# A Mamba2, cross-attention and quantised feed-forward layer: GpSimd's order of splits and query sums, the place of the second one-hot table, and a last layer norm computed by VectorE and ScalarE together

## The chip, the cores and the metric

The kernel runs on one core of one Trainium2 chip. The metric is device time of one launch in microseconds (us). The core's engines are TensorE (PE; its weight loads are PEld), VectorE (DVE), ScalarE (ACT), GpSimd (POOL) and SyncE (SP), which issues the DMAs. Each has its own instruction stream, and they wait for each other on counting semaphores.

## The reference, cut to what matters

```python
x = _layernorm(x + mamba2(x, ...))          # 2 x 256 tokens of 512; no part of this stage is changed
x = _layernorm(x + xattn(x, ctx, ...))
x = _layernorm(x + ffn(x, ...))             # the last layer norm

def _layernorm(x, eps=1e-05):
    m = jnp.mean(x, axis=-1, keepdims=True); v = jnp.var(x, axis=-1, keepdims=True)
    return (x - m) / jnp.sqrt(v + eps)

def xattn(text, features, Wq_w, Wq_b, Wk_w, Wk_b, fn_w, qn_w, kn_w):
    features_n = rmsnorm(features, fn_w)
    Q = rmsnorm(jnp.einsum('btd,fd->btf', text, Wq_w) + Wq_b, qn_w)      # needs the mean of Q*Q
    K = rmsnorm(jnp.einsum('bsd,fd->bsf', features_n, Wk_w) + Wk_b, kn_w)
    attn = softmax(jnp.einsum('btf,bsf->bts', Q, K) / sqrt(512))
    return jnp.einsum('bts,bsf->btf', attn, features_n)

def ffn(x, qweight_gu, qzeros_gu, scales_gu, g_idx_gu, qweight_down, ..., g_idx_down):
    # 4-bit weights: W[i,j] = sc[g_idx[i],j] * (wq[i,j] - (zq[g_idx[i],j] + 1))
    gate, up = split(x @ dequant(gu), 1376)
    return (silu(gate) * up) @ dequant(down)
```

## The kernel before

The kernel has two blocks. `mamba` fills the first 782 us and is the same in both kernels. `attend_and_feed` holds cross-attention and the feed-forward; everything changed is in it. Every engine's order is written out by hand; there is no planner.

**Tiling.** The 512 tokens are 4 tiles of 128 (`tt` or `t`); tiles 0 and 1 are batch 0, tiles 2 and 3 batch 1. A matrix product in 32-bit precision is made of three passes over a high and a low half of each operand: ScalarE copies a tensor to its rounded high half, and VectorE or GpSimd subtracts it to get the low half. `split_low(i)` on GpSimd (L1900) makes the low half of piece i: 0 to 3 are features of batch 0, 4 to 7 keys of batch 1 (`a_late_lo`), 8 to 11 features of batch 1. `low_key` on VectorE (L1682, `x_lo<-k_t`) makes those of batch 0's keys.

**Queries.** ScalarE writes each of 4 query pieces (L1572) and its square (L1576, into the tile that the trace calls csb). `add_queries(b)` on GpSimd (L1907) adds four squares in three steps as they come. TensorE's `sum_queries(b)` (L1409) sums over partitions, VectorE's `mean` and GpSimd's `query_root` give the norm, and `maximum(t)` (L1699) and `exponential(t)` follow the scores. `score(0)`, the first product with the keys (L1369, L1370, L1373), waits for three low keys by `pe.wait_ge(S["kb_lo"], 3)`.

**One-hot tables.** `one_hot(..., n)` on VectorE builds, in three instructions n = 0, 1, 2 (L1229, L1231, L1233), a table with which TensorE gathers scales and zero points: `hot_gu` for gate and up, `hot_dn` for down. Each is used first by `gather_part(0)` and `gather_down(0)`.

**Words.** `words(i)` on VectorE (L1746, `a_nib<-a_q_gu`) unpacks 4-bit weights with four instructions of 128x128, `expand_part(i)` (L1757, L1761) dequantises them. In VectorE's order `words(0)` stands ahead of `add_attention(0)`, `expand_part(0)`, `mean(1)` and `add_attention(1)`.

**Feed-forward.** 11 tiles `f` of up to 128 hidden columns. TensorE computes gate (`hidden(2f)`), up (`hidden(2f+1)`) and the down product of tile f-1, each 12 matmuls of 128x512 for whole tiles, with gathers between. `gather_down(f)` is L1465 and L1467.

**Last layer norm.** After the last down product VectorE takes each of the four token tiles in turn: residual add (L1875), two statistics instructions and the variance plus epsilon (L1193, L1195, L1197: `normalize_rows`). GpSimd takes the inverse root (L1887) and, for tiles 0 to 2, minus mean and minus mean times root; ScalarE normalises tiles 0 to 2 (L1651), VectorE tile 3 (L1880). SyncE issues one output DMA of 256 KB a tile in order 0, 1, 2, 3.

Of the kernel before, what the change touches and what calls it, by code (L numbers as in the profile page):

```python
# [1237 lines left out]
def attend_and_feed(nc, ctx, dram, x, feat, k_t, ident, neg_half, banks, rstd, csb, halves, ones2, hot, ln, ln_s):  # L1238
# [11 lines left out]
    o_neg, o_nm = sb("o_neg", [P, TT, 1]), sb("o_nm", [P, TT, 1])  # L1250
# [80 lines left out]
    with nc.Block() as block:  # L1331
        @block.sync
        def _(sp):
# [31 lines left out]
        def _(pe):  # L1365
# [171 lines left out]
            pe.wait_ge(hot["dn"][2], 3)  # L1537
# [22 lines left out]
        def _(act):  # L1560
# [88 lines left out]
            def normalize_out(tt):  # L1649
                act.wait_ge(S["o_nm"], tt + 1)  # L1650
                nc.scalar.activation(x[:, tt, :], x[:, tt, :], ACT.Identity, bias=o_nm[:, tt, :],  # L1651
                                     scale=o_rln[:, tt:tt + 1]).then_inc(S["out_act"], 1)

# [18 lines left out]
            for tt in range(TT - 1):  # L1672
                normalize_out(tt)

        @block.vector
        def _(dve):
# [134 lines left out]
            for n in range(3):  # L1811
                one_hot(nc, dve, hot, idx["dn"], at_idx["dn"], "dn", 10, n)
# [60 lines left out]
            for tt in range(TT):  # L1873
                dve.wait_ge(S["dn"], tt + 1)
                nc.vector.tensor_tensor(x[:, tt, :], out_bank[tt][:], x[:, tt, :], ALU.add).then_inc(S["x_att"], 1)  # L1875
                dve.wait_ge(S["x_att"], TT + tt + 1)
# [5 lines left out]

        @block.gpsimd
        def _(pool):
# [68 lines left out]
            for tt in range(TT):  # L1953
                if tt < TT - 1:
                    pool.wait_ge(S["row_ln"], 3 * (TT + tt) + 2)
                    nc.gpsimd.tensor_scalar(o_neg[:, tt, :], o_mv[:, tt, 0:1], -1.0, None, ALU.mult)\
                        .then_inc(S["o_neg"], 1)
                root(S["row_rln"], (S["row_ln"], 3 * (TT + tt) + 3), o_rln, o_var[:, tt, :], tt)
                if tt < TT - 1:
                    pool.wait_ge(S["o_neg"], tt + 1)  # L1960
                    pool.wait_ge(S["row_rln"], TT + tt + 1)
                    nc.gpsimd.tensor_tensor(o_nm[:, tt, :], o_neg[:, tt, :], o_rln[:, tt:tt + 1], ALU.mult)\
                        .then_inc(S["o_nm"], 1)
# [92 lines left out]
```

## Time and profile before

| what | value |
|---|---|
| median of 3 runs | 961.3 us (961.11, 961.30, 964.17) |
| the profiled execution's own time | 963.51 us |
| its span | 961.6 us, so 1.9 us lie around it |
| mean granted TensorE clock over the span | 0.985 |
| PE busy | 918.4 us (96%) |
| DVE busy | 821.6 us (85%) |
| ACT busy | 606.2 us (63%) |
| POOL busy | 341.8 us (36%) |

All start times below are us from the span's start. In a timeline row the number in brackets is how long the engine stood idle before it, and `<-` names what ended that; `x4` is a run of four instructions merged in one row. `PEclk` is the granted clock of TensorE as a share of full speed. A stretch row has its length, then the busy time and count of PE, PEld, DVE, ACT and POOL, then PEclk, DMA share and GB/s. In a row that groups by line, busy us and mean ns stand behind the first bar.

### The profile page before, as it was taken

Reading aid. Unit: us, or ns where it says so; the run is one execution under the profiler, and the core shown is the slowest. Engines: PE = TensorE matmul, PEld = TensorE weight load, DVE = VectorE, ACT = ScalarE, POOL = GpSimd, SP = SyncE. Lnnn points to the kernel's source line nnn. Section 1 sums busy time; section 2 is a strip of 40 time slices with the busy share of each in tenths; the row PEclk is TensorE's granted clock in tenths of the full one; section 3 lists DMA queues with packets and bytes.
Section 4 is the critical chain, followed back from the end, with each engine's and each line's share of the span. In section 5 each row is a group of like instructions: output and inputs, shape, how many; then the busy total and the mean of one; then the engine's idle time right before and its main releaser. Section 6 shows DMA issues by size and latency. Waiting matters only on the chain. (4 is left out here: it accounts for less than half of the span.)

```text
span 961.6 us, 16954 instructions
## 1 busy us (share of the span) xinstructions
PE 918.4 (96%) x4926; PEld 716.3 (74%) x4926; DVE 821.6 (85%) x1186; ACT 606.2 (63%) x1201; POOL 341.8 (36%) x303
## 2 busy tenths in 40 slices
PE   6999899999999999999999999999999988889996
PEld 5787677777777777777777777777777767767774
DVE  5998798889888888988888898888889887888885
ACT  6765766767776776777677677767767735222332
POOL 1332214233322423332242333334233356344543
PEclk9999999999999999999999999999999989989999
DMA  8741254444444455354445434444543320400001
GB/s 269 244 132 55 88 180 137 158 172 132 155 169 136 133 160 165 131 156 166 136 136 167 155 131 156 171 131 144 157 159 133 109 68 11 118 1 1 1 1 44
DMA packets 99176, 121.80 MB, mean 127 GB/s; under 512 B 8535, under 2 KB 75135, under 8 KB 99005
## 3 DMA queue, kind: packets, MB, share of 16 engines
q1 hardware_dynamic: 99133, 121.27, 38.9%
q8 instruction: 22, 0.36, 0.2%
q14 instruction: 21, 0.17, 0.1%
HBM read 119.81 MB, written 1.44 MB: 126 GB/s over the span
## 5 line engine op out<-in xcount | busy, mean ns | idle before, releaser
L41 PE MATMUL bank<-x_hi,w_hi 128*128 128x512 f32 x580 | 229.4, 396 | 15.7 <-DVE x_lo L458 7.8
L679 DVE SCALAR_TENSOR_TENSOR m_v<-bank,conv_w,m_v 128x510 f32<-128x510 f32 (+2 forms) x240 | 178.7, 745 | 65.2 <-ACT m_v L967 46.5
L1144 POOL TENSOR_TENSOR m_o_lo<-m_raw_o,m_o_hi 128x512 fp32r<-128x512 f32 x64 | 83.6, 1306 | 409.4 <-DVE m_y_lo L1038 399.2
L41 PE MATMUL bank<-x_hi,w_lo 128*128 128x512 f32 x580 | 228.1, 393 | 0.0
L41 PE MATMUL bank<-x_lo,w_hi 128*128 128x512 f32 x580 | 228.0, 393 | 0.0
L41 PEld LDWEIGHTS bank<-x_hi,w_hi 128*128 128x128 f32 x580 | 109.9, 189 | 40.9 <-DVE x_lo L458 7.8
L910 ACT ACTIVATE m_ex<-csb,ncs_tok 128x256 f32<-128x256 f32 x256 | 127.7, 499 | 14.7 <-DVE m_sc L994 14.3
L41 PEld LDWEIGHTS bank<-x_lo,w_hi 128*128 128x128 f32 x580 | 109.8, 189 | 23.9
L41 PEld LDWEIGHTS bank<-x_hi,w_lo 128*128 128x128 f32 x580 | 109.6, 189 | 23.5
L994 DVE TENSOR_TENSOR m_sc<-m_ex,cb 128x1536 f32<-128x1536 f32 x64 | 112.5, 1758 | 2.4 <-ACT m_ex L912 2.4
L41 PE MATMUL bank<-m_o_hi,m_y_hi 128*128 128x512 f32 x256 | 106.4, 416 | 0.0
L41 PE MATMUL bank<-m_o_hi,m_y_lo 128*128 128x512 f32 x256 | 101.2, 395 | 0.0
L41 PE MATMUL bank<-m_o_lo,m_y_hi 128*128 128x512 f32 x256 | 99.9, 390 | 0.0
L912 ACT ACTIVATE m_ex<-csb,ncs_tok 128x128 f32<-128x128 f32 x256 | 99.6, 389 | 0.0
L797 PE MATMUL bank<-m_sc,m_x_tok 128*64 128x256 f32 (+1 forms) x1024 | 97.3, 332 | 0.5 <-DVE m_x_tok L1002 0.4
L797 PEld LDWEIGHTS bank<-m_sc,m_x_tok 128*64 128x64 f32 x1024 | 63.5, 136 | 41.6 <-issue 22.4
L985 DVE TENSOR_TENSOR w_lo<-raw_main,w_hi 128x1024 fp32r<-128x1024 f32 x64 | 78.6, 1229 | 0.0
L923 ACT ACTIVATE m_y_hi<-m_yg,norm_w 128x512 fp32r<-128x512 f32 x64 | 46.2, 723 | 49.7 <-DVE m_yg L1051 49.7
L900 ACT ACTIVATE w_hi<-raw_main 128x1024 fp32r<-128x1024 f32 x64 | 67.3, 1051 | 13.0 <-DMA raw_main<-in_w_main 13.0
L670 POOL TENSOR_SCALAR_AFFINE_SELECT csb<-csb 128x1024 f32<-128x1024 f32 x64 | 70.7, 1105 | 12.2 <-POOLq L1172 12.2
L967 ACT ACTIVATE m_v<-bank,conv_b,conv_w 128x512 f32<-128x512 f32 x63 | 48.8, 775 | 38.2 <-PE bank L41 38.1
L959 ACT ACTIVATE m_gate_th<-bank 128x512 f32<-128x512 f32 x63 | 37.5, 596 | 45.0 <-PE bank L41 45.0
(234 smaller groups left out, 1664.8 us busy)
## 6 DMA issues: line engine op xcount, KB each, us to landing
raw_main<-in_w_main SPq DMA_DIRECT2D x66, 512.0 KB, 6.0
csb<-cs_rows SPq DMA_DIRECT2D x64, 512.0 KB, 3.8
csb<-cs_rows SPq DMA_DIRECT2D x64, 256.0 KB, 5.3
m_raw_o<-in_w_out SPq DMA_DIRECT2D x64, 256.0 KB, 6.0
raw<-in_w_side SPq DMA_DIRECT2D x17, 256.0 KB, 4.8
m_xs<-in_ctx_t SPq DMA_DIRECT2D x8, 256.0 KB, 5.1
k_t<-in_q_dn SPq DMA_DIRECT2D x8, 256.0 KB
feat<-in_ctx_tok SPq DMA_DIRECT2D x2, 768.0 KB, 9.7
```

The costliest lines, as they stand in the source:

```text
L41: ins = nc.tensor.matmul(out, w, x, start=first and n == 0, stop=last and n == len(pairs) - 1, skip_group_check=extra)
L670: return nc.gpsimd.affine_select(out=diag, in_=diag, pattern=[[0, 8], [1, P]], base=0, channel_multiplier=-1, compare_op=ALU.is_ge, fill=m ...
L679: return nc.vector.scalar_tensor_tensor(out=v3[:, :, k:], in0=p3[:, :, 0:SEQ - k], scalar=w, in1=v3[:, :, k:], op0=ALU.mult, op1=ALU.add)
L797: ins = nc.tensor.matmul(bank[64 * h:64 * h + 64, b * SEQ + s * P:(b + 1) * SEQ], x_tok[:, j % 2, 2 * b + s, 64 * h:64 * h + 64], sc[:, j ...
L900: nc.scalar.activation(w_hi[:, j % 2, :], raw[:, j % 2, :], ACT.Copy).then_inc(S["w_hi"], 1)
L910: nc.scalar.activation(ex[:, u, 0:SEQ], csb[:, j % 2, u, 0:SEQ], ACT.Exp, bias=ncs_tok[:, 2 * b, bass.ds(head, 1)])
L912: nc.scalar.activation(ex[:, u, SEQ:BLK], csb[:, j % 2, u, SEQ:BLK], ACT.Exp, bias=ncs_tok[:, 2 * b + 1, bass.ds(head, 1)]).then_inc(S["ex ...
L923: nc.scalar.activation(y_hi[:, oj % 2, :], yg[:, oj % 2, :], ACT.Copy, scale=norm_w[:, bass.ds(m, 1)]).then_inc(S["y_hi"], 1)
L967: nc.scalar.activation(v[:, j % 2, :], bank_x[:], ACT.Identity, bias=conv_b[:, bass.ds(p, 1)], scale=conv_w[:, bass.ds(p, 1), TAPS - 1:TAP ...
L985: nc.vector.tensor_tensor(w_lo[:, j % 2, :], raw[:, j % 2, :], w_hi[:, j % 2, :].bitcast(F32), ALU.subtract).then_inc(S["w_lo"], 1)
L994: nc.vector.tensor_tensor(sc[:, j % 2, :, :].rearrange("p (h b) n -> p h b n", h=2), ex[:].rearrange("p (h b) n -> p h b n", h=2), both, A ...
L1144: nc.gpsimd.tensor_tensor(o_lo[:, uj % 2, :], raw_o[:, uj % 2, :], o_hi[:, uj % 2, :].bitcast(F32), ALU.subtract).then_inc(S["o_lo"], 1)
```

## The change

Four edits are made, all in `attend_and_feed`.

- GpSimd runs `add_queries(0)` ahead of `split_low(0, 1)` and, before `split_low(8, 9)`, waits until `words(0)` on VectorE is done.
- `hot_dn` is built by VectorE later: its first two instructions between `normalize(3)` and `low_y(3)`, its third in feed-forward tile 0 behind `words_down(0)`. TensorE's wait for the table moves from before the loop to `gather_down(0)`.
- In the last layer norm, ScalarE takes the sums of tiles 0 and 1 (a Copy with accumulation, then a Square of the centred value with accumulation); GpSimd turns them into means, and into one root for both. VectorE keeps statistics of tiles 2 and 3 alone, and normalises tiles 2, 1 and 3; ScalarE normalises tile 0.
- SyncE issues the outputs in order 2, 0, 1, 3.

```diff
@@ attend_and_feed, buffers
-    o_neg, o_nm = sb("o_neg", [P, TT, 1]), sb("o_nm", [P, TT, 1])
+    o_neg, o_nm, o_sum, o_ssq = [sb(n, [P, 2]) for n in "o_neg o_nm o_sum o_ssq".split()]
@@ sync
-            for tt in range(TT):
-                if tt < TT - 1:
-                    sp.wait_ge(S["out_act"], tt + 1)
-                else:
-                    sp.wait_ge(S["y"], TT + 1)
+            for tt, ready in ((2, (S["y"], TT + 1)), (0, (S["out_act"], 1)), (1, (S["y"], TT + 2)), (3, (S["y"], TT + 3))):
+                sp.wait_ge(*ready)
                 sp.dma_start(dram["out"].rearrange("b s n -> (b s) n")[tt * P:tt * P + P, :], x[:, tt, :])\
                     .then_inc(S["out"], 16)
@@ tensor, gather_down
                 reach(pe, S["gu_w"], min(2 * f + 4, 2 * NF))
+                if f == 0:
+                    pe.wait_ge(hot["dn"][2], 3)
@@ tensor, before the feed-forward loop
             pe.wait_ge(S["xt_lo"], TT)
-            pe.wait_ge(hot["dn"][2], 3)
@@ scalar, end
-            for tt in range(TT - 1):
-                normalize_out(tt)
+            for tt in range(2):
+                act.wait_ge(S["x_att"], TT + tt + 1)
+                nc.scalar.activation(gate_th[:, tt, :], x[:, tt, :], ACT.Copy, accum_out=o_sum[:, tt:tt + 1])\
+                    .then_inc(S["ssq"], 1)
+            for tt in range(2):
+                act.wait_ge(S["o_neg"], tt + 1)
+                act.wait_ge(S["ssq"], 2 * KT + tt + 1)
+                nc.scalar.activation(gate_th[:, tt, :], x[:, tt, :], ACT.Square, bias=o_neg[:, tt:tt + 1],
+                                     accum_out=o_ssq[:, tt:tt + 1]).then_inc(S["ssq"], 1)
+            act.wait_ge(S["o_nm"], 1)
+            nc.scalar.activation(x[:, 0, :], x[:, 0, :], ACT.Identity, bias=o_nm[:, 0:1], scale=o_rln[:, 0:1])\
+                .then_inc(S["out_act"], 1)
@@ vector
             low_x(3)
-            for n in range(3):
-                one_hot(nc, dve, hot, idx["dn"], at_idx["dn"], "dn", 10, n)
             mean(0)
...
             normalize(3)
+            one_hot(nc, dve, hot, idx["dn"], at_idx["dn"], "dn", 10, 0)
+            one_hot(nc, dve, hot, idx["dn"], at_idx["dn"], "dn", 10, 1)
             low_y(3)
...
                 if f < NF - 1:
                     words_down(f)
+                if f == 0:
+                    one_hot(nc, dve, hot, idx["dn"], at_idx["dn"], "dn", 10, 2)
...
                 nc.vector.tensor_tensor(x[:, tt, :], out_bank[tt][:], x[:, tt, :], ALU.add).then_inc(S["x_att"], 1)
-                dve.wait_ge(S["x_att"], TT + tt + 1)
-                normalize_rows(nc, S["row_ln"], dve, x, tt, o_stats, o_mv, o_var, 3 * (TT + tt))
-            tt = TT - 1
-            dve.wait_ge(S["row_rln"], 2 * TT)
-            nc.vector.tensor_scalar(x[:, tt, :], x[:, tt, :], o_mv[:, tt, 0:1], o_rln[:, tt:tt + 1], ALU.subtract,
-                                    ALU.mult).then_inc(S["y"], 1)
+                if tt >= 2:
+                    dve.wait_ge(S["x_att"], TT + tt + 1)
+                    normalize_rows(nc, S["row_ln"], dve, x, tt, o_stats, o_mv, o_var, 3 * (TT + tt - 2))
...
+            dve.wait_ge(S["row_rln"], TT + 1)
+            normalize_out(2)
+            dve.wait_ge(S["row_rln"], TT + 2)
+            dve.wait_ge(S["ssq"], 2 * KT + 4)
+            nc.vector.tensor_scalar(x[:, 1, :], x[:, 1, :], o_neg[:, 1:2], o_rln[:, 1:2], ALU.add, ALU.mult)\
+                .then_inc(S["y"], 1)
+            dve.wait_ge(S["row_rln"], TT + 3)
+            normalize_out(3)
@@ gpsimd
+            add_queries(0)
             split_low(0, 1)
-            add_queries(0)
             query_root(0)
             split_low(2, 3, 4, 5, 6, 7)
             add_queries(1)
+            pool.wait_ge(S["nib"], KT)
             split_low(8, 9)
@@ gpsimd, end
+            for tt in range(2):
+                pool.wait_ge(S["ssq"], 2 * KT + tt + 1)
+                nc.gpsimd.tensor_scalar(o_neg[:, tt:tt + 1], o_sum[:, tt:tt + 1], -1.0 / HID, None, ALU.mult)\
+                    .then_inc(S["o_neg"], 1)
+            root(S["row_rln"], (S["row_ln"], 3 * TT + 3), o_rln, o_var[:, 2, :], 2)
+            pool.wait_ge(S["ssq"], 2 * KT + 4)
+            both = o_var[:, 0:2, :].rearrange("p a b -> p (a b)")
+            nc.gpsimd.tensor_scalar(both, o_ssq[:], 1.0 / HID, LN_EPS, ALU.mult, ALU.add).then_inc(S["sq_add"], 1)
+            pool.wait_ge(S["sq_add"], 2 * (KT - 1) + 1)
+            nc.gpsimd.tensor_tensor(o_rln[:, 0:2], both, neg_half[:, 0:2], ALU.pow).then_inc(S["row_rln"], 1)
+            pool.wait_ge(S["row_rln"], TT + 2)
+            nc.gpsimd.tensor_tensor(o_nm[:], o_neg[:], o_rln[:, 0:2], ALU.mult).then_inc(S["o_nm"], 1)
+            root(S["row_rln"], (S["row_ln"], 3 * TT + 6), o_rln, o_var[:, 3, :], 3)
```

GpSimd at the start of cross-attention, before. `a_gu_lo<-feat` are splits 0 to 3, `a_late_lo` 4 to 7, `w_lo<-feat` 8 and 9, `csb<-csb` the adding of query squares.

```order
L1900 TENSOR_TENSOR a_gu_lo<-feat,a_gu_hi 128x512 x2
L1907 TENSOR_TENSOR csb<-csb 128x256 x3
L1911 TENSOR_TENSOR a_rq<-a_msq,neg_half 128x2
L1900 TENSOR_TENSOR a_gu_lo<-feat,a_gu_hi 128x512 x2
L1900 TENSOR_TENSOR a_late_lo<-k_t,a_late_hi 128x512 x4
L1907 TENSOR_TENSOR csb<-csb 128x256 x3
L1900 TENSOR_TENSOR w_lo<-feat,w_hi 128x512 x2
```

The same place after:

```order
L1922 TENSOR_TENSOR csb<-csb 128x256 x3
L1915 TENSOR_TENSOR a_gu_lo<-feat,a_gu_hi 128x512 x2
L1926 TENSOR_TENSOR a_rq<-a_msq,neg_half 128x2
L1915 TENSOR_TENSOR a_gu_lo<-feat,a_gu_hi 128x512 x2
L1915 TENSOR_TENSOR a_late_lo<-k_t,a_late_hi 128x512 x4
L1922 TENSOR_TENSOR csb<-csb 128x256 x3
L1915 TENSOR_TENSOR w_lo<-feat,w_hi 128x512 x2
```

The first three adds moved ahead of splits 0 and 1; the wait ahead of splits 8 and 9 adds no row.

VectorE at the end of cross-attention and the start of feed-forward tile 0, before. `x_lo<-bank` is `low_y`, `a_nib` the words, `feat<-feat,bank` gate and h.

```order
L1736 TENSOR_TENSOR x_lo<-bank,x_hi 128x4x128
L1730 TENSOR_SCALAR x_rows<-x_rows,a_y_mv,a_y_rln 128x512
L1736 TENSOR_TENSOR x_lo<-bank,x_hi 128x4x128
L1746 TENSOR_SCALAR a_nib<-a_q_gu,a_shift_gu 128x128 x4
L1771 TENSOR_SCALAR a_nib_dn<-k_t,a_shift 128x512
L1854 SCALAR_TENSOR_TENSOR feat<-feat,bank 128x512
L1757 TENSOR_TENSOR csb<-a_nib,bank 128x512
L1761 TENSOR_TENSOR csb<-csb,bank 128x512
L1780 TENSOR_TENSOR csb<-a_nib_dn,bank 128x512
L1786 TENSOR_TENSOR feat<-csb,bank 128x512
L1865 SCALAR_TENSOR_TENSOR feat<-feat,bank 128x512
```

The same place after:

```order
L1739 TENSOR_TENSOR x_lo<-bank,x_hi 128x4x128
L1733 TENSOR_SCALAR x_rows<-x_rows,a_y_mv,a_y_rln 128x512
L1229 TENSOR_SCALAR a_at_dn<-a_idx_dn 42x1376
L1231 TENSOR_SCALAR hot_dn<-a_at_dn,group_dn 42x1376
L1739 TENSOR_TENSOR x_lo<-bank,x_hi 128x4x128
L1749 TENSOR_SCALAR a_nib<-a_q_gu,a_shift_gu 128x128 x4
L1774 TENSOR_SCALAR a_nib_dn<-k_t,a_shift 128x512
L1233 SCALAR_TENSOR_TENSOR hot_dn<-a_at_dn,group_dn,hot_dn 42x1376
L1859 SCALAR_TENSOR_TENSOR feat<-feat,bank 128x512
L1760 TENSOR_TENSOR csb<-a_nib,bank 128x512
```

Two instructions of 42x1376 now stand between `normalize(3)` and `low_y(3)`, and the third between `words_down(0)` and the gate product.

VectorE at the end of the kernel, before, from the third tile's add to the end (two tiles with four rows each stand ahead of it).

```order
L1875 TENSOR_TENSOR x_rows<-bank,x_rows 128x512
L1193 BN_STATS a_o_stats<-x_rows 128x6
L1195 BN_AGGR a_o_mv<-a_o_stats 128x2
L1197 TENSOR_SCALAR a_o_var<-a_o_mv 128x1
L1875 TENSOR_TENSOR x_rows<-bank,x_rows 128x512
L1193 BN_STATS a_o_stats<-x_rows 128x6
L1195 BN_AGGR a_o_mv<-a_o_stats 128x2
L1197 TENSOR_SCALAR a_o_var<-a_o_mv 128x1
L1880 TENSOR_SCALAR x_rows<-x_rows,a_o_mv,a_o_rln 128x512
```

The same place after, all of it:

```order
L1880 TENSOR_TENSOR x_rows<-bank,x_rows 128x512 x3
L1193 BN_STATS a_o_stats<-x_rows 128x6
L1195 BN_AGGR a_o_mv<-a_o_stats 128x2
L1197 TENSOR_SCALAR a_o_var<-a_o_mv 128x1
L1880 TENSOR_TENSOR x_rows<-bank,x_rows 128x512
L1193 BN_STATS a_o_stats<-x_rows 128x6
L1195 BN_AGGR a_o_mv<-a_o_stats 128x2
L1197 TENSOR_SCALAR a_o_var<-a_o_mv 128x1
L1886 TENSOR_SCALAR x_rows<-x_rows,a_o_mv,a_o_rln 128x512
L1893 TENSOR_SCALAR x_rows<-x_rows,a_o_neg,a_o_rln 128x512
L1886 TENSOR_SCALAR x_rows<-x_rows,a_o_mv,a_o_rln 128x512
```

The statistics of tiles 0 and 1 are gone from VectorE, and two normalisations came to its end.

## Rows read from the trace of the kernel before

**Rows 1.** Chain that ended last, merged: start us, us, engine and line.
```profile
849.38 5.42 PE bank L41 x12
...
855.18 3.01 PE bank L41 x12
```

**Rows 2.** Stretches; then PEclk (share of full clock), DMA share, GB/s.
```profile
797.00:800.30 3.30, 2.97 (x7) 2.42 (x8) 3.27 (x7) 0.89 (x2) 0.00 (x0) 0.50 0.00 0
848.00:855.00 7.00, 6.24 (x28) 4.46 (x28) 6.53 (x13) 1.95 (x4) 4.44 (x4) 0.51 0.00 0
```

**Rows 3.** VectorE, timeline at 790: start us, us, line, op, tiles.
```profile
790.05 1.53 DVE L1208 TENSOR_SCALAR x_rows<-x_rows,ln_mv,ln_rln 128x512 f32<-128x512 f32 x1
791.50 1.52 DVE L1229 TENSOR_SCALAR a_at_gu<-a_idx_gu 36x512 bf16<-36x512 int32 x1
...
793.81 1.24 DVE L1233 SCALAR_TENSOR_TENSOR hot_gu<-a_at_gu,group_gu,hot_gu 36x512 bf16<-36x512 bf16 x1
```

**Rows 4.** GpSimd, timeline: splits and query sums; a group counts several.
```profile
789.90 2.84 POOL L1900 TENSOR_TENSOR a_gu_lo<-feat,a_gu_hi 128x512 fp32r<-128x512 f32 x2
...
794.92 0.73 POOL L1907 TENSOR_TENSOR csb<-csb 128x256 f32<-128x256 f32 x1 [0.42 <-ACT csb L1576]
...
813.28 2.53 POOL L1900 TENSOR_TENSOR w_lo<-feat,w_hi 128x512 fp32r<-128x512 f32 x2
```

**Rows 5.** TensorE, timeline of 793 to 820: idle time before in brackets.
```profile
793.80 1.04 PE L1381 MATMUL bank<-ident,x_rows 128*128 128x128 f32 x8
797.33 0.77 PE L1369 MATMUL bank<-x_hi,a_q_hi 128*128 128x512 f32 x1 [2.49 <-DVE x_lo L1682]
...
819.67 0.24 PE L1454 MATMUL bank<-a_tab_gu,hot_gu 12*128 12x128 bf16 x1 [1.14 <-DVE csb L1761]
```

**Rows 6.** VectorE, timeline at 799: the second one-hot table.
```profile
799.10 0.85 DVE L1229 TENSOR_SCALAR a_at_dn<-a_idx_dn 42x1376 bf16<-42x1376 int32 x1
...
800.59 1.64 DVE L1233 SCALAR_TENSOR_TENSOR hot_dn<-a_at_dn,group_dn,hot_dn 42x1376 bf16<-42x1376 bf16 x1
```

**Rows 7.** VectorE, timeline of 813 to 831: words and second batch's maximum.
```profile
813.32 2.96 DVE L1746 TENSOR_SCALAR a_nib<-a_q_gu,a_shift_gu 128x128 uint32<-128x128 uint32 x4
...
824.66 0.69 DVE L1699 TENSOR_REDUCE a_smax<-bank 128x1 f32<-128x512 f32 x1 [0.73 <-PE bank L1373]
...
830.21 0.87 DVE L1746 TENSOR_SCALAR a_nib<-a_q_gu,a_shift_gu 128x128 uint32<-128x128 uint32 x4
```

**Rows 8.** VectorE, timeline of 840 to 845: entry into the feed-forward.
```profile
841.56 0.69 DVE L1736 TENSOR_TENSOR x_lo<-bank,x_hi 128x512 fp32r<-128x512 f32 x1 [1.47 <-ACT x_hi L1594]
...
844.65 0.69 DVE L1854 SCALAR_TENSOR_TENSOR feat<-feat,bank 128x512 f32<-128x512 f32 x1 [1.01 <-ACT feat L1661]
```

**Rows 9.** TensorE, timeline of 846 to 849: gathers in the first feed-forward tile.
```profile
846.72 0.39 PE L1465 MATMUL bank<-a_tab_dn,hot_dn 30*128 30x512 bf16 x1 [0.78 <-DVE csb L1761]
...
848.76 0.27 PE L1454 MATMUL bank<-a_tab_gu,hot_gu 12*128 12x128 bf16 x1 [1.65 <-DVE feat L1786]
```

**Rows 10.** TensorE's last matmuls of the kernel.
```profile
949.99 3.72 PE L41 MATMUL bank<-w_lo,w_hi 96*128 96x512 f32 x15 [0.80 <-issue]
```

**Rows 11.** VectorE: first and last residual add, last instruction.
```profile
950.97 0.69 DVE L1875 TENSOR_TENSOR x_rows<-bank,x_rows 128x512 f32<-128x512 f32 x1 [3.09 <-PE bank L41]
...
956.17 0.68 DVE L1875 TENSOR_TENSOR x_rows<-bank,x_rows 128x512 f32<-128x512 f32 x1
...
958.65 0.55 DVE L1880 TENSOR_SCALAR x_rows<-x_rows,a_o_mv,a_o_rln 128x512 f32<-128x512 f32 x1 [0.67 <-POOL a_o_rln L1887]
```

**Rows 12.** SyncE's queue, the last output's issue.
```profile
959.22 0.33 SPq L1360 DMA_DIRECT2D out<-x_rows  x1
```

**Rows 13.** The stretch in which the last output moved, as Rows 2.
```profile
960.00:960.75 0.75, 0.00 (x0) 0.00 (x0) 0.00 (x0) 0.00 (x0) 0.00 (x0) 0.50 0.90 341
```

**Rows 14.** ScalarE, groups: us, mean ns, idle before.
```profile
L1651 ACT ACTIVATE x_rows<-x_rows,a_o_nm,a_o_rln 128x512 f32<-128x512 f32 x3 | 2.4, 812 | 7.1 <-POOL a_o_nm L1962 7.1
...
L1583 ACT ACTIVATION_READ_ACCUMULATOR csb<-bank,a_nmax,a_rq 128x1 f32 x4 | 0.8, 194 | 0.0
```

More of the change, by code:

```diff
@@ L1647, in high_down @@
                 nc.scalar.activation(w_hi[0:m, b, :], w_dn[0:m, b, :], ACT.Copy).then_inc(S["w_hi"], 1)
[L1649 to L1652, printed above, removed]
             for f in range(NF):
@@ L1875, in _, with normalize_out @@
                 nc.vector.tensor_tensor(x[:, tt, :], out_bank[tt][:], x[:, tt, :], ALU.add).then_inc(S["x_att"], 1)
-                dve.wait_ge(S["x_att"], TT + tt + 1)
-                normalize_rows(nc, S["row_ln"], dve, x, tt, o_stats, o_mv, o_var, 3 * (TT + tt))
-            tt = TT - 1
-            dve.wait_ge(S["row_rln"], 2 * TT)
-            nc.vector.tensor_scalar(x[:, tt, :], x[:, tt, :], o_mv[:, tt, 0:1], o_rln[:, tt:tt + 1], ALU.subtract,
-                                    ALU.mult).then_inc(S["y"], 1)
+                if tt >= 2:
+                    dve.wait_ge(S["x_att"], TT + tt + 1)
+                    normalize_rows(nc, S["row_ln"], dve, x, tt, o_stats, o_mv, o_var, 3 * (TT + tt - 2))
+            def normalize_out(tt):
+                nc.vector.tensor_scalar(x[:, tt, :], x[:, tt, :], o_mv[:, tt, 0:1], o_rln[:, tt:tt + 1], ALU.subtract,
+                                        ALU.mult).then_inc(S["y"], 1)
+            dve.wait_ge(S["row_rln"], TT + 1)
[6 more added lines that the diff above has]
+            normalize_out(3)
         @block.gpsimd
@@ L1952, in _ @@
                     low_part(2 * f + 4)
[L1953 to L1963, printed above, removed]
+            for tt in range(2):
[11 more added lines that the diff above has]
+            root(S["row_rln"], (S["row_ln"], 3 * TT + 6), o_rln, o_var[:, 3, :], 3)
 def build(nc, dram):
```

## Prediction

> **What bounds the kernel now.** The chain of waits was read first, to see which engine ends the kernel. Up to 782 us nothing is changed. In the feed-forward it is TensorE: one piece of 12 matmuls follows the other, each some 3.0 us [rows 1], so what is saved earlier arrives at the end in full. Next came the granted clock by stretches, since the same 12 matmuls take 5.42 us in the piece that starts at 849.38 and 3.01 in the next one [rows 1]; the clock there was 0.51, the lower of its two levels (1.2 against 2.4 GHz) [rows 2]. Then the timelines of 782 to 849, where TensorE waits for VectorE: 2.49 us ahead of `score(0)` and 1.14 ahead of `gather_part(1)` [rows 5], 0.78 and 1.65 in feed-forward tile 0 [rows 9]. Last the tail: TensorE ends at 949.99 + 3.72 = 953.71 [rows 10], yet the last output is issued only at 959.22 [rows 12], because VectorE takes four tiles in turn.
>
> **Splits behind the query sums.** GpSimd runs splits 0 and 1 from 789.90 to 792.74 [rows 4]. Beside them and the adds VectorE is slow: `x_rows` 128x512 takes 1.53 us, `a_at_gu` 36x512 takes 1.52, the third table instruction 1.24 [rows 3]. The same forms with GpSimd idle or at small work: `x_rows` 0.55 [rows 11]; the 42x1376 table instructions 0.85 and 1.64 [rows 6], which at 512 of 1376 columns make 0.32 and 0.61. The second instruction has a slot of 793.81 - 793.02 = 0.79 [rows 3] against (1.49 - 0.85) x 512/1376 = 0.24 [rows 6]. That saves 1.0 + 1.2 + 0.5 + 0.6 = 3.3 us of VectorE ahead of the last low key. The key that TensorE waits for would be there at about 797.3 - 3.3 = 794.0. TensorE is busy with transposes until 793.80 + 1.04 = 794.84 [rows 5], so `score(0)` starts at 794.9 and not at 797.33: **-2.4 us**. The other 0.9 is cover. The bounds are 0 (no instruction gets faster) and 2.5 (the whole wait).
>
> The adds themselves don't come sooner, they wait for ScalarE's squares: the third ran at 794.92, released by ScalarE, and ended at 795.65 [rows 4]; that is early enough for `sum_queries(0)`, which follows `score(0)`. Splits 0 and 1 then run from 795.65 to 798.5. Behind them on GpSimd stands `query_root(0)`, which can't start before `score(0)` and the sums are through, at about 798.1: at most 0.4 late, and that has to pass through `maximum(0)` to ScalarE, while TensorE has `score(1)` to do (12 matmuls). I take 0.
>
> The wait of 2.49 us was followed by a granted clock of 0.50 over 7 matmuls [rows 2]. A step is 5.42/12 = 0.45 us at the low level, 3.01/12 = 0.25 at the high one [rows 1]. If the clock stays high: 7 x 0.20 = **-1.4 us**; bounds 0 and -1.4.
>
> The Trainium skill (GPSIMD Engine Reference, Key points) says that GpSimd shares its SBUF interfaces with VectorE and collides with two-port modes and with instructions of two SBUF inputs. The trace agrees for 1.53 against 0.55 [rows 3, 11]. The rule also speaks against the change: the adds stay beside two low keys, which have two SBUF inputs. Were both doubled from 0.7 us, the last key would come at 795.4, and the sum would be 0.5 smaller.
>
> **GpSimd holds splits 8 and 9 for the words.** `words(0)` takes 2.96 us from 813.32 [rows 7] beside splits 8 and 9 (813.28 to 815.81) [rows 4], and the same four instructions take 0.87 at 830.21 [rows 7]: 2.1 us of VectorE. Only part of it is on the path. TensorE waited 1.14 us for `expand_part(0)` behind those words [rows 5]: **-1.1**. VectorE idled 0.73 ahead of `maximum(2)` at 824.66 [rows 7], since `score(2)` wasn't done; score(2) now comes earlier, VectorE is late instead, and that idle time goes: **-0.7**. Bounds: 0, and 2.1 + 0.7 = 2.8. Queued behind the new wait on GpSimd are splits 8 and 9, then `row_root(0)`, `query_root(1)` and `row_root(1)`. The hold lasts about the length of the words, 0.9 us. `row_root(0)` serves `normalize(0)`, which on VectorE stands behind `expand_part(0)` and `add_attention(1)`; the splits ended at 815.81 and `expand_part(0)` near 819.5 [rows 4, 5], so 3.7 us cover it. Splits 8 and 9 themselves are needed for batch 1's attention, more than 10 us on. Price 0; without that cover it would be 0.9.
>
> **The second one-hot table.** It is taken out in front of `mean(0)`, where it ran from 799.10 to 802.23 [rows 6]. It was beside `score(0)`; in the new order that room is needed, since `mean(0)` is due at 798.2. So this edit earns nothing alone, but without it the -3.8 above would end at 802. Instructions one and two (1.49 us together [rows 6]) go into 1.47 us of VectorE idle ahead of `low_y(3)` [rows 8]: 0. The third, 1.64 us [rows 6], goes into 1.01 us of idle ahead of the gate product [rows 8]: 0.6 too long. Everything behind it in tile 0 is waited for by TensorE (0.78 and 1.65 [rows 9]), so **+0.6**; bounds 0.5 and 1.6 (the idle time gone). TensorE's new wait in `gather_down(0)` is met before the gate product that it already waits behind: 0.
>
> **The last layer norm.** Now four tiles pass VectorE at (956.17 - 950.97)/3 = 1.73 us each [rows 11]; add plus statistics of the last end at 958.65 - 0.67 = 957.98, root and normalisation bring it to 959.20 [rows 11]. After: adds 0, 1, 2 back to back to 953.1, statistics of tile 2 to 954.2 (1.73 - 0.69 = 1.04), add and statistics of tile 3 to 954.2 + 1.8 = 956.0, then three normalisations of 0.5: 957.5. ScalarE needs two Copies and two Squares; this form isn't in the trace. The dearest near row is 0.81 for one pass and 0.19 for the accumulator [rows 14]: 951.7 + 4 x 1.0 = 955.7; GpSimd's three small steps about 1.1; one pass of 0.81 gives tile 0 at 957.6. With passes overlapping as low as 0.75 it is 956.7. I take 957.1. Issues: tile 2 at 956.5, tile 0 at 957.1, tiles 1 and 3 some 0.4 apart, the last at 957.9 instead of 959.22.
>
> But the transfers now lie on each other. The last one moved 256 KB at 341 GB/s with 0.90 of the DMA engines [rows 13]: 0.77 us, 0.78 after its issue. Four in a row from 957.3 end at 960.4 instead of 960.75, so of 1.3 us about **-0.4 to -0.5** is left; I take 0.5. Bounds: 0 (tile 0 late at 957.6) and 1.3.
>
> The Trainium skill (DMA: Bandwidth & Descriptors, Anatomy of one DMA) gives a constant 2.0 us plus bytes over 436e9 for each DMA. Taken per DMA, the end would follow the issue, and the tail would give 1.3 and not 0.5; the row of 0.90 engine share speaks for queueing.
>
> **The sum.** -2.4 - 1.4 - 1.8 + 0.6 - 0.5 = -5.5 us. Against its own 963.5 us the profiled execution would take 958.0. The median of the runs is 961.3, 2.2 below; what makes that difference isn't shown, one of the three runs (964.17) lies up there too. I put the same 5.5 on the median: **955.8 us**. The forecast's own range is 954.3 to 957.3. From about 2.9 us (0.3%) on, a measurement of this kernel tells a change from none.
>
> **Rivals.**
> - *The clock is not regained* (0.17). The clock fell also after a wait of only 1.65 us [rows 9, 2], and other waits stay. Then the 1.4 goes: 957.2. Against it: TensorE has no wait left between 790 and `score(1)`.
> - *The clock is regained at the feed-forward too* (0.10). All that follows comes at another moment; the piece at 849.38 would cost 3.0 and not 5.4 [rows 1]: 953.4. Against it: the waits in tile 0 are longer, not shorter.
> - *VectorE was not slowed by GpSimd* (0.10), but by, say, incoming DMAs or the integer type. Then 1.53, 1.52 and 2.96 stay, `score(0)` starts at 797.3, and what is left is +0.6 - 0.5: 961.4. For it: SyncE issues this block's loads just before 790. Against it: by 813 it has long issued them, and the same words take 0.87 when GpSimd is idle [rows 7].
> - *The low clock lasts in the feed-forward* (0.05), the slower side. The third one-hot instruction makes tile 0's waits 2.25 instead of 1.65 us in the gap ahead of 849, behind which the clock was low [rows 9, 2]. Each piece of 12 matmuls at the low level costs 2.4 us more [rows 1]. From the third further piece on it is slower than before (7.2 against 5.5), with four 965.4. Against it: behind that gap TensorE has no further wait to lower it.
>
> **Chances.** Forecast 0.58, rivals as given. The range reaches over the first two rivals and stops ahead of the third: 953.0 to 959.0. Faster by over 0.3%: 0.85 (forecast, clock rivals less their edge); within: 0.11; slower: 0.04.
>
> **What would show it.** TensorE's idle ahead of `score(0)` under 0.3 us, at a clock of 1.00; `x_rows`, `a_at_gu` near 0.55 and 0.35; `words(0)` near 0.9; the first full feed-forward piece at about 844 and not 849.4; the gate product of tile 0 right behind the third table instruction without idle time; the last output issued some 1.3 us nearer to TensorE's end. The forecast is wrong if the low keys come late again, or if TensorE's waits in tile 0 grow by well over 0.6.

## The result, and the profile after

| | before | changed |
|---|---|---|
| median, 6 runs each beside each other | 962.60 us | 956.97 us (954.45 to 958.71) |
| ratio | | 0.9941, 95% interval 0.9925 to 0.9957 |
| profiled execution, own time | 963.51 us | 957.32 us |
| its span | 961.6 us | 955.5 us |
| mean granted clock in it | 0.985 | 0.993 |

The change makes the kernel 5.6 us faster (0.6%). The forecast was 955.8 us from a median of 961.3, a gain of 5.5.

The untouched first block ended 1.1 us later in the profile of after: the first transpose of the attention starts at 782.23 us before and at 783.31 after, and between 781.0 and 784.5 us in the eleven other profiles. So the profiles are compared from that transpose on.

| us from the first transpose to | before | changed | gain | gain forecast |
|---|---|---|---|---|
| start of `score(0)` | 15.10 | 12.80 | 2.3 | 2.4 |
| end of `score(1)` (first projection behind it) | 22.55 | 18.93 | 3.6 | 3.8 |
| `gather_part(1)` | 37.44 | 32.64 | 4.8 | 4.9 |
| feed-forward, tile 0 | 60.08 | 54.58 | 5.5 | 5.6 |
| first gate product on VectorE | 62.42 | 57.18 | 5.2 | 5.0 |
| first down product, `down(0)` | 76.21 | 69.53 | 6.7 | 5.0 |
| end of TensorE | 171.48 | 164.85 | 6.6 | 5.0 |
| end of the span | 179.37 | 172.19 | 7.2 | 5.5 |

VectorE of after at the start of the attention, timeline, columns as before:

```profile
791.13 0.54 DVE L1208 TENSOR_SCALAR x_rows<-x_rows,ln_mv,ln_rln 128x512 f32<-128x512 f32 x1
791.59 0.41 DVE L1229 TENSOR_SCALAR a_at_gu<-a_idx_gu 36x512 bf16<-36x512 int32 x1
...
792.42 0.74 DVE L1233 SCALAR_TENSOR_TENSOR hot_gu<-a_at_gu,group_gu,hot_gu 36x512 bf16<-36x512 bf16 x1
...
794.48 0.84 DVE L1685 TENSOR_TENSOR x_lo<-k_t,x_hi 128x512 fp32r<-128x512 f32 x1
...
810.81 0.86 DVE L1749 TENSOR_SCALAR a_nib<-a_q_gu,a_shift_gu 128x128 uint32<-128x128 uint32 x4
```

These answer to [rows 3] and [rows 7]: 1.53 became 0.54, 1.52 became 0.41, 1.24 became 0.74, and the words of 2.96 take 0.86. The low key at 794.48 takes 0.84 beside an add; in the kernel before, the two keys took 0.82 and 0.67. GpSimd of after:

```profile
797.13 2.55 POOL L1915 TENSOR_TENSOR a_gu_lo<-feat,a_gu_hi 128x512 fp32r<-128x512 f32 x2
...
811.75 2.53 POOL L1915 TENSOR_TENSOR w_lo<-feat,w_hi 128x512 fp32r<-128x512 f32 x2 [1.33 <-ACT w_hi L1610]
```

Splits 0 and 1 run behind the adds; splits 8 and 9 start as the words end (810.81 + 0.86 = 811.67). The bracket names ScalarE, but that isn't what was waited for: it began to write `w_hi` at 810.06, and in the kernel without the hold GpSimd starts 0.70 us behind that. The wait was for the words. TensorE of after at `score(0)`, and its clock there:

```profile
796.11 0.48 PE L1366 MATMUL bank<-x_hi,a_q_hi 128*128 128x512 f32 x1
```

```profile
797.00:800.30 3.30, 3.30 (x18) 2.76 (x17) 1.92 (x4) 2.41 (x5) 3.21 (x4) 1.00 0.00 0
842.00:850.00 8.00, 5.81 (x37) 4.25 (x38) 7.35 (x15) 3.01 (x5) 5.10 (x4) 1.00 0.00 0
```

No idle time stands ahead of `score(0)` (2.49 us in [rows 5]), and the clock is at the upper of its two levels (2.4 GHz) where [rows 2] had the lower. The second stretch holds a surprise: behind the waits of tile 0 the clock stays high as well. There is also a third place, which the prediction doesn't have. The first row below is `score(2)` in the kernel before, the second is the same product after:

```profile
820.90:824.40 3.50, 3.50 (x10) 2.77 (x9) 2.96 (x8) 0.00 (x0) 2.65 (x3) 0.53 0.00 0
816.30:819.20 2.90, 2.90 (x17) 2.37 (x14) 2.78 (x9) 0.11 (x1) 1.61 (x3) 1.00 0.00 0
```

The kernel before ran `score(2)` at the lower level as well, behind the wait of 1.14 us, and took 4.46 us for it (820.01 to 824.47); after, it takes 2.91. TensorE of after at the start of the feed-forward:

```profile
842.54 0.39 PE L1464 MATMUL bank<-a_tab_dn,hot_dn 30*128 30x512 bf16 x1 [0.98 <-DVE csb L1764]
...
844.58 0.22 PE L1451 MATMUL bank<-a_tab_gu,hot_gu 12*128 12x128 bf16 x1 [1.66 <-DVE feat L1789]
...
844.93 0.50 PE L41 MATMUL bank<-x_hi,a_gu_hi 128*128 128x512 f32 x1
...
852.52 0.37 PE L1464 MATMUL bank<-a_tab_dn,hot_dn 30*128 30x512 bf16 x1 [1.17 <-DVE csb L1764]
```

The waits of tile 0 are 0.98 and 1.66 us ([rows 9]: 0.78 and 1.65). The piece at 844.93 then runs at the high clock, and a new wait of 1.17 us stands ahead of `gather_down(1)`. VectorE shows why:

```profile
838.93 1.64 DVE L1233 SCALAR_TENSOR_TENSOR hot_dn<-a_at_dn,group_dn,hot_dn 42x1376 bf16<-42x1376 bf16 x1
840.49 0.67 DVE L1859 SCALAR_TENSOR_TENSOR feat<-feat,bank 128x512 f32<-128x512 f32 x1
...
847.18 2.88 DVE L1749 TENSOR_SCALAR a_nib<-a_q_gu,a_shift_gu 128x128 uint32<-128x128 uint32 x4
```

The third table instruction is followed by the gate product without idle time, as forecast. The words at 847.18, which are those of tile 1, take 2.88 us beside GpSimd. They did so before too, but the 5.42 us piece covered them.

The tail of after: TensorE, then ScalarE's passes, SyncE's last issue, and two stretches of DMA.

```profile
944.45 3.71 PE L41 MATMUL bank<-w_lo,w_hi 96*128 96x512 f32 x15 [0.79 <-issue]
```

```profile
946.14 0.63 ACT L1667 ACTIVATE feat<-x_rows 128x512 f32<-128x512 f32 x1 [3.14 <-DVE x_rows L1880]
946.68 0.19 ACT L1667 ACTIVATION_READ_ACCUMULATOR feat<-x_rows 128x1 f32 x1
...
947.46 0.71 ACT L1672 ACTIVATE feat<-x_rows,a_o_neg 128x512 f32<-128x512 f32 x1
...
950.90 0.81 ACT L1675 ACTIVATE x_rows<-x_rows,a_o_nm,a_o_rln 128x512 f32<-128x512 f32 x1 [1.93 <-POOL a_o_nm L1980]
```

```profile
952.60 0.45 SPq L1357 DMA_DIRECT2D out<-x_rows  x1
```

```profile
951.75:952.25 0.50, 0.00 (x0) 0.00 (x0) 0.50 (x1) 0.00 (x0) 0.00 (x0) 1.00 1.02 389
952.75:954.50 1.75, 0.00 (x0) 0.00 (x0) 0.00 (x0) 0.00 (x0) 0.00 (x0) 0.50 1.03 384
```

TensorE ends at 948.16. A pass with its accumulator takes 0.73 to 0.80 us; 1.0 was the bound. The last issue comes 4.44 us behind TensorE's end instead of 5.51, so 1.07 us earlier. From about 952.6 on three outputs move end to end with all DMA engines busy, at 384 GB/s, and from the last issue to the end of the span it takes 2.90 us instead of 2.38. That is why only 0.55 of the 1.07 arrives.

### The profile page after: what moved, and what is told of

The parts are those of the page before. It is cut to its first block and busy times, and to the rows that moved or that the text cites. A ratio compares the mean times of both kernels' runs of the same rounds, so it can differ in the third digit from the quotient of the medians.

```text
span 955.5 us, 16954 instructions
## 1 busy us (share of the span) xinstructions
PE 914.1 (96%) x4926; PEld 713.9 (75%) x4926; DVE 815.9 (85%) x1182; ACT 607.4 (64%) x1207; POOL 341.2 (36%) x300
```

## The experiments

The times are device us. The experiments ran in three groups, each on one chip and beside the kernel before (medians 963.58, 963.40 and 963.77); between groups the ratios are compared.

| kernel | median | before | ratio (95%) | score(0) | feed-forward | down(0) | end |
|---|---|---|---|---|---|---|---|
| changed, again | 955.98 | 963.40 | 0.9922 (0.9905 to 0.9939) | 12.53 | 54.30 | 69.46 | 172.21 |
| splits first again | 960.64 | 963.58 | 0.9973 (0.9961 to 0.9986) | 14.54 | 56.29 | 71.92 | 174.65 |
| without the hold | 958.73 | 963.58 | 0.9955 (0.9941 to 0.9970) | 12.56 | 55.29 | 70.98 | 173.70 |
| table early | 956.95 | 963.58 | 0.9929 (0.9907 to 0.9952) | 12.80 | 54.97 | 69.69 | 172.43 |
| old last norm | 957.63 | 963.58 | 0.9939 (0.9916 to 0.9961) | 12.92 | 54.61 | 70.87 | 174.03 |
| GpSimd's edits alone | 957.55 | 963.40 | 0.9938 (0.9922 to 0.9954) | 12.94 | 55.05 | 69.75 | 172.97 |
| hold for words(5) | 955.04 | 963.40 | 0.9913 (0.9897 to 0.9929) | 12.88 | 54.62 | 68.31 | 171.03 |
| and for words(1) | 957.53 | 963.40 | 0.9945 (0.9926 to 0.9963) | 12.79 | 53.75 | 70.22 | 172.96 |
| that, waits filled | 954.06 | 963.77 | 0.9911 (0.9894 to 0.9928) | 12.45 | 53.41 | 67.11 | 169.89 |
| words(5), waits filled | 955.83 | 963.77 | 0.9919 (0.9903 to 0.9935) | 12.01 | 53.75 | 68.75 | 171.42 |
| before, one wait filled | 960.77 | 963.77 | 0.9967 (0.9955 to 0.9979) | 14.65 | 56.82 | 71.52 | 174.74 |

The last four columns are us from the first transpose in each kernel's own profile. Each is one execution, with one course of the clock, and scatters: in the ten profiles with the query sums first, the order is the same up to `score(0)`, and it starts at 12.01 to 12.94 us. Differences of a few tenths mean something only where the rows between two columns explain them. The end is steadier: from TensorE's last matmul to the end of the span it takes 7.34 to 7.43 us in the nine profiles with the new last norm and 7.89 to 7.98 in the four with the old one.

**The changed kernel again** (no edit)

> The changed kernel itself, beside its variants on one chip. Expected: ratio to the kernel before 0.994, 5.7 us faster; from TensorE's first transpose of the attention to score(0) 12.8 us. Whether the first full feed-forward piece runs at the high clock is open: it did in one profile and not in the variant with the old last norm.

It was 7.4 us faster than before on this chip, against 5.6 on the first. Its profile had the clock low for 3.4 us in the first feed-forward pieces, the first profile nowhere in the feed-forward. So even the same kernel goes either way there. And it made no difference: `down(0)` starts at 69.46 here and at 69.53 there, because with the low clock the wait of 1.17 us ahead of `gather_down(1)` is gone.

**Splits first**

```diff
-            add_queries(0)
             split_low(0, 1)
+            add_queries(0)
```

> The changed kernel with one edit undone: GpSimd runs splits 0 and 1 ahead of the first query sums again. Theory (GpSimd beside VectorE slows VectorE's two-port and two-input instructions): x_rows at the fourth token tile back from 0.54 to about 1.5 us, a_at_gu from 0.41 to about 1.5, and TensorE's wait ahead of score(0) back from none to about 2.5 us. With the low clock that followed that wait before, 3.7 us slower than the changed kernel, about 960.7 against 957.0; without it 2.4 slower. Rival (the slow instructions came from the DMAs or the integer type): x_rows stays at 0.54 and the time within 0.5 us of 957.0.

VectorE, TensorE, and the stretches at `score(0)` and at the feed-forward of this kernel:

```profile
791.23 1.50 DVE L1208 TENSOR_SCALAR x_rows<-x_rows,ln_mv,ln_rln 128x512 f32<-128x512 f32 x1
792.65 1.50 DVE L1229 TENSOR_SCALAR a_at_gu<-a_idx_gu 36x512 bf16<-36x512 int32 x1
```

```profile
798.29 0.48 PE L1366 MATMUL bank<-x_hi,a_q_hi 128*128 128x512 f32 x1 [1.32 <-DVE x_lo L1685]
```

```profile
797.00:801.00 4.00, 2.71 (x12) 2.24 (x13) 3.13 (x6) 3.02 (x6) 1.59 (x2) 1.00 0.00 0
842.00:850.00 8.00, 6.35 (x38) 5.09 (x38) 7.03 (x14) 2.55 (x5) 2.98 (x3) 0.71 0.00 0
```

The instructions are slow again, so the rival falls. But the wait is 1.32 us, not 2.5, and the clock behind it stays at 1.00; `score(0)` comes 1.7 us later than in the changed kernel. TensorE's transposes end later than in the kernel before (13.22 us from the first one instead of 12.61) and `score(0)` can start 0.56 earlier, and both make the wait shorter. Instead the clock is lower at the feed-forward (0.71). Against the two measured ratios of the changed kernel the undoing costs 3 to 5 us (0.9973 against 0.9941 and 0.9922).

**Without the hold**

```diff
-            pool.wait_ge(S["nib"], KT)
             split_low(8, 9)
```

> The changed kernel without GpSimd's wait for the words ahead of splits 8 and 9. Theory: words(0) back from 0.86 to 2.5 to 3 us, TensorE waits about 1.1 us ahead of gather_part(1); 1.1 to 1.8 us slower than the changed kernel, 958.1 to 958.8. Rival (attend(0) ends later than the words anyway, and the moved splits already gave the room): words(0) slow, but the time within 0.5 us of 957.0.

`words(0)` in this kernel:

```profile
809.95 2.97 DVE L1749 TENSOR_SCALAR a_nib<-a_q_gu,a_shift_gu 128x128 uint32<-128x128 uint32 x4
```

TensorE ahead of `gather_part(1)`, and the stretch of `score(2)` behind it:

```profile
816.30 0.24 PE L1451 MATMUL bank<-a_tab_gu,hot_gu 12*128 12x128 bf16 x1 [1.14 <-DVE csb L1764]
```

```profile
816.70:819.60 2.90, 2.90 (x15) 2.37 (x14) 2.80 (x9) 0.21 (x1) 1.61 (x3) 1.00 0.00 0
```

The words take 2.97 us, and `gather_part(1)` comes 0.96 us later than in the changed kernel (33.60 against 32.64), the feed-forward 0.7 us. By the ratios it is 1.3 to 3.2 us slower than the changed kernel (0.9955 against 0.9941 and 0.9922), with overlapping intervals. That fits the theory's 1.1 to 1.8 and doesn't fix its size. `score(2)` runs at the high clock here, and VectorE has no idle time ahead of `maximum(2)`, with the hold or without.

**Table early**

```diff
+            for n in range(3):
+                one_hot(nc, dve, hot, idx["dn"], at_idx["dn"], "dn", 10, n)
             mean(0)
```
(with the three calls further down taken out)

> The changed kernel with the whole second one-hot table ahead of mean(0) again. The prediction's view: mean(0) can't run before the table is done, so some 2 us of the gain at score(0) are lost again, about 959. Rival: score(1) on TensorE covers most of mean(0)'s delay, and the third table instruction no longer delays the gate product of the first feed-forward tile; then the loss is under 0.3 us at exponential(1) and 0.3 comes back in the feed-forward, so no difference, 957.0.

The median can't be told from the changed kernel's, as the rival said. `score(1)` ends 0.3 us later (19.25 against 18.93), the feed-forward starts 0.4 later, the gate product is 0.15 later (57.33 against 57.18), and the end 0.2. So the table's place is worth 0.2 us in the profiles and nothing that the medians show.

**Old last norm**: every hunk on the output's layer norm undone, the other edits kept

```diff
-            for tt, ready in ((2, (S["y"], TT + 1)), (0, (S["out_act"], 1)), (1, (S["y"], TT + 2)), (3, (S["y"], TT + 3))):
-                sp.wait_ge(*ready)
+            for tt in range(TT):
+                if tt < TT - 1:
+                    sp.wait_ge(S["out_act"], tt + 1)
+                else:
+                    sp.wait_ge(S["y"], TT + 1)
...
+            for tt in range(TT - 1):
+                normalize_out(tt)        # on ScalarE
```

> The changed kernel with the old last layer norm and the old order of the outputs. Theory (the last three outputs queue on the DMA engines): TensorE's end to the end of the span 7.9 us instead of 7.3, so 0.5 us slower than the changed kernel, about 957.5. Rival (each DMA costs its own 2 us whatever lies beside it): 1.3 us slower, about 958.3.

From TensorE's end to the end of the span it took 7.94 us, against 7.34 in the changed kernel and 7.41 in its second profile: 0.5 to 0.6. This is the theory of queued outputs. The median (ratio 0.9939 against 0.9941 and 0.9922) is too coarse to show it.

**GpSimd's edits alone**: the kernel before with these lines

```diff
+            add_queries(0)
             split_low(0, 1)
-            add_queries(0)
...
             add_queries(1)
+            pool.wait_ge(S["nib"], KT)
             split_low(8, 9)
```

> The kernel before with GpSimd's two edits alone (query sums first, splits 8 and 9 held for the words); table and last norm as before. Theory from the undo runs: the table is worth 0.2 and the last norm 0.6, so GpSimd's edits carry the rest: 0.8 us slower than the changed kernel, ratio to before 0.995. Rival (the prediction's view that the table in front of mean(0) holds the gain back): 2 us or more slower than the changed kernel, ratio 0.996 or above.

0.9938, where the changed kernel had 0.9922 beside it: 1.6 us slower, between the two theories, with overlapping intervals. The profile says 0.8 (172.97 against 172.19), of which the old tail is 0.64. Two moved lines and one wait on GpSimd carry about nine tenths of the profile's gain (6.4 of 7.2), and eight tenths of the gain in the ratios.

**Hold for words(5)**

```diff
+                if f == 0:
+                    pool.wait_ge(S["nib"], 6 * KT)
                 pool.wait_ge(S["h_hi"], f + 1)
```

> The changed kernel, with GpSimd held in feed-forward tile 0 ahead of the low half of h until the words of tile 1 (words(5)) are done. Theory: in the changed kernel words(5) takes 2.88 us beside GpSimd and TensorE waits 1.17 us behind it for gather_down(1); with the hold words(5) takes 0.87 and that wait goes: 1.0 to 1.2 us faster than the changed kernel where the clock is high there, nothing where it is low. About 956.2 against 957.0. Rival (the low halves come too late for the first down product): TensorE waits as long for GpSimd instead, same time or up to 1 us slower.

```profile
846.88 0.87 DVE L1749 TENSOR_SCALAR a_nib<-a_q_gu,a_shift_gu 128x128 uint32<-128x128 uint32 x4
```

These words now take 0.87 us, the wait of 1.17 ahead of `gather_down(1)` is gone, and `down(0)` is 1.2 us earlier (68.31 against 69.53). The median is 0.9 lower than the changed kernel's; the intervals overlap.

**And for words(1)**

```diff
+            pool.wait_ge(S["nib"], 2 * KT)
             split_low(10, 11)
```

> As the variant before, and GpSimd also holds splits 10 and 11 until words(1) is done. Theory: words(1) takes 0.87 instead of 1.91 us beside the splits; VectorE is what TensorE waits for around transpose_y(1), so maximum(2) comes 1.0 earlier until score(2) bounds it, and the feed-forward starts 0.3 to 0.8 us earlier. Rival: splits 10 and 11 become what attend(2) waits for; they are needed about 3.5 us after they now end, so that should not be. About 955.7.

`words(1)` takes 0.87 us and the feed-forward starts 0.9 us earlier, and still the kernel is 2.5 us slower than the one above; all six of its runs are slower than all six of that one. Its clock, in the stretch of the first full piece:

```profile
844.00:848.00 4.00, 4.00 (x11) 3.03 (x10) 2.41 (x7) 0.85 (x2) 1.87 (x2) 0.50 0.00 0
```

The low clock is back, with a mean over the span of 0.986 to 0.990 in all six runs (0.992 in all six of the variant above).

**That, with TensorE's waits filled**

```diff
+                if f == 0:
+                    for _ in range(4):
+                        nc.tensor.matmul(out_bank[3][:], gu_hi[:, 1, 0, :], xt_hi[:, 0, :], start=True, stop=True)
                 if f < NF - 1:
                     gather_down(f)
+                    if f == 0:
+                        for _ in range(6): ...        # the same matmul
```

> The variant with both holds (words(5) and words(1)), and TensorE fills its two waits in feed-forward tile 0 with 10 spare matmuls of 128x512 whose result nothing reads (4 ahead of gather_down(0), 6 ahead of gather_part(4), about 0.235 us each at the high clock). Theory (in that variant the low clock of 6.8 us behind tile 0's waits cost more than the earlier start gave): the clock stays at 1.00 there, the first full piece takes 3.0 and not 5.4 us, 2.4 us faster than that variant, about 954 to 955. Rival (the low clock has nothing to do with the idle time): the clock is low all the same, and the spare matmuls cost 0 to 1 us: 957.5 to 958.5.

TensorE, and the stretch behind:

```profile
838.24 1.10 PE L1546 MATMUL bank<-x_hi,a_gu_hi 128*128 128x512 f32 x4
...
839.69 1.67 PE L1551 MATMUL bank<-x_hi,a_gu_hi 128*128 128x512 f32 x6
...
841.76 0.51 PE L41 MATMUL bank<-x_hi,a_gu_hi 128*128 128x512 f32 x1
```

```profile
842.00:850.00 8.00, 8.00 (x41) 5.79 (x41) 6.55 (x17) 2.92 (x5) 5.04 (x4) 1.00 0.00 0
```

The spare matmuls lie where TensorE stood idle and delay nothing (`gather_part(4)` comes 6.7 us behind the start of tile 0 in both kernels), and the clock stays high. By the ratios 3.3 us are won by added work (0.9911 against 0.9945), and all five runs are faster than all six of the kernel above, though on another chip. So in that kernel TensorE's idle time was needed for the low clock behind tile 0. It isn't enough by itself: behind waits of 0.98 and 1.66 us the changed kernel kept its high clock in one profile and lost it in the other. 954.06 is the lowest median of all, but its ratio is no better than that of hold for words(5) (0.9913), and its interval overlaps both of the changed kernel's.

**Hold for words(5), with waits filled** (the kernel above without the hold for `words(1)`)

> The variant that holds for words(5) alone, with the same 10 spare matmuls. In its profile the clock was high behind tile 0 already; theory: nothing to win in that state, same time as that variant, 955.0, at most 0.3 slower. Rival (the spare matmuls hold up the gathers): 0.5 us slower or more.

0.0006 in the ratio above the variant without them, 0.6 us, within the intervals: neither theory nor rival is shown. In its profile the clock fell in tile 0 itself, ahead of the spare matmuls. Tile 0 started 0.9 us earlier, its first products ran slowly, and `gather_down(0)`, behind four spare matmuls at full speed (1.09 us), came 0.4 us late. That filling wins only where the clock would else fall behind it fits the three kernels and isn't tested further.

**Before, with one wait filled**

```diff
             transpose_x(3)
+            for _ in range(10):
+                nc.tensor.matmul(bank_row(0)[:], xt_hi[:, 1, 0:P], xt_hi[:, 0, :], start=True, stop=True)
             score(0)
```

> The kernel before, with 10 spare matmuls of 128x512 between transpose_x(3) and score(0), where TensorE waits 2.49 us; nothing reads their result. The prediction gave 1.4 us of the gain to the clock regained at score(0). If that holds, the clock is high from score(0) on and the kernel is 1.0 to 1.4 us faster than before, about 962.2. Rival (another clock drop takes its place later, or the drop is there in only some executions): under 0.5 us.

```profile
796.30 2.55 PE L1505 MATMUL bank<-x_hi 128*128 128x512 f32 x10
799.11 0.47 PE L1369 MATMUL bank<-x_hi,a_q_hi 128*128 128x512 f32 x1 [0.27 <-DVE x_lo L1684]
```

```profile
797.00:801.00 4.00, 3.73 (x17) 2.76 (x16) 4.00 (x9) 2.60 (x6) 0.43 (x1) 1.00 0.00 0
850.00:858.00 8.00, 6.83 (x36) 4.83 (x36) 7.30 (x12) 1.86 (x3) 4.02 (x4) 1.00 0.00 0
```

`score(0)` and `score(1)` run at the high clock, 6.1 us to the projection (20.76 - 14.65) against 7.45 before. That is the prediction's 1.4, measured at 1.34. The median gained more, 3.2 us by the ratio: in this profile `score(2)` and the feed-forward's start were at 1.00 too. Keeping TensorE busy early also moves everything behind it, so that later drops come or stay away; how much of the 3.2 is which isn't settled.

## Why the prediction was right

- **Splits behind the sums, -2.4:** 2.3. The reason holds, since undoing it brings 1.50 and 1.50 us back. The undo run costs only 1.7 at `score(0)`: in it the third table instruction stayed at 0.74 us, and VectorE reached the slow `x_rows` 0.34 us earlier than before (7.48 against 7.82 us from the first transpose), while the last key took 1.15.
- **The collision rule of the Trainium skill (GPSIMD Engine Reference, Key points) against the change, 0.5 less:** the two low keys took 0.68 and 0.84, not double. For a key beside an add the size was 0.2 us in most profiles and 0.5 in two (1.15 in splits first, 1.16 in words(5), waits filled).
- **Clock at score(0), -1.4:** 1.3 between `score(0)` and the projection, in the changed kernel and in the filled one.
- **Hold, -1.1:** -1.2 up to `gather_part(1)` in the profiles, and 0.96 between the kernels with and without it.
- **Hold, -0.7:** the number came out between `gather_part(1)` and the feed-forward, but by luck; this step failed. With the hold taken out the feed-forward is 0.7 us later, not 1.8 as the two terms together say. VectorE's idle time ahead of `maximum(2)` doesn't come back then, so the hold didn't remove it. It came from `score(2)` at the lower clock, 4.46 us long instead of 2.91. The filled kernel agrees: it has no hold, ran `score(2)` at 1.00, and takes 21.67 us from `gather_part(1)` to the feed-forward against 22.64 before. From `gather_part(1)` to `maximum(2)` it is 4.99 us before, and 4.20 and 4.21 in the two kernels that have no hold and the high clock. The 0.7 is regained clock, in a place which the prediction didn't look at.
- **Table, +0.6:** +0.26 between the start of tile 0 and the gate product (2.34 became 2.60). VectorE began tile 0's words 0.2 us earlier against TensorE, and the overlap of following instructions gave the rest. The sentence that without this edit the gain would end at 802 failed. With the early table `mean(0)` runs 2.7 us later, but TensorE has `score(1)` to do meanwhile and then waits 0.16 us; 0.3 arrives at the projection.
- **Last norm, -0.5:** -0.55, with the last issue 1.07 earlier where 1.3 was forecast. Taken as a constant behind each issue, the 2 us of the Trainium skill (DMA: Bandwidth & Descriptors, Anatomy of one DMA) would have given the whole 1.07, and 0.52 of it was lost to queueing. That section of the Trainium skill is on DMAs issued by GpSimd; these are SyncE's.
- **Missing term:** the rival of a clock regained at the feed-forward too, held for one in ten. In the profile it happened: 5.42 us became 3.0. Only half arrived, because VectorE's words of 2.88 us became the bound. From the feed-forward's start to `down(0)`, 16.13 us became 14.95: 1.2. Across executions it comes and goes (clock 0.988 to 0.997 in the changed kernel's runs).
- **The 2.2 us between profile and median before:** the prediction left them open. Of 50 later executions of the kernel before, the 9 with a mean clock of 0.990 or 0.991 took 960.1 to 961.5 us, and the 41 with 0.985 to 0.987 took 962.6 to 965.8. The profile (0.985, 963.51 us) is like the 41, two of the first three times (961.11 and 961.30) are like the 9. So the forecast's 955.8 stood on a base that few executions have.

So the splits, the clock at `score(0)`, the hold up to `gather_part(1)` and the last norm were right in mechanism and size. The second term of the hold had the right number for a wrong reason, the table cost 0.3 less than said, and the clock at the feed-forward was left out of the sum. The last two went the same way and showed in the profile, whose gain is 7.2. The median gained 5.6 beside the first runs and 7.4 on the second chip. That 5.6 lies within 0.1 of the forecast gain is luck in part.

## What to carry to other kernels

When a VectorE instruction of a form you know lasts two to four times its time, look at what GpSimd does in that very interval, and move or hold GpSimd's work if it has slack. After a wait of TensorE is gone, ask what covered the next engine there; half of a regained clock went to VectorE. When an idle time ends with another engine's instruction, look at the clock under that instruction before you credit the gain to an edit. Look at the mean clock of each execution of the kernel before too, since its median depends on how many of them had the drops. Where a short wait of TensorE can't be removed, spare matmuls in it are worth a try, and the result has to be timed, as such filling gave about 3 us in two kernels and nothing that shows in a third.

## What the runs showed of the hardware

- Four unpacking instructions of 128x128 (integers) take 0.86 us with GpSimd idle and up to 2.97 beside GpSimd's subtractions; a table instruction of 36x512 0.41 against 1.50.
- An earlier start can be slower: 0.9 us earlier into the feed-forward, 1.9 us later at the end of the profile and 2.5 in the median, with the granted clock at 0.50 in the first full piece. With TensorE's waits filled the clock was 1.00 and the end 3.1 us earlier.
- The clock fell behind waits of 1.14 us (ahead of `score(2)`, before) and stayed high behind the same wait in the kernel without the hold. So the length of the last wait alone doesn't decide it.
- Output DMAs of 256 KB issued at 951.74, 952.12 and 952.60 queued: three moved in a row at 384 GB/s, all 16 engines busy.
